# State-space phase of a two-layer network: norm chain, last columns and two of sixteen products with C on other engines

### Which function is being tuned?

```python
xn = x * jax.lax.rsqrt(jnp.mean(x * x, axis=-1, keepdims=True) + EPS) * norm_scale
proj = xn @ in_w + in_b
hidden, gate = jnp.split(proj, 2, axis=-1)
xp = jnp.pad(hidden, ((0, 0), (Kk - 1, 0), (0, 0)))
conv = sum((conv_w[k] * xp[:, k:k + Tlen, :] for k in range(Kk))) + conv_b
conv = jax.nn.silu(conv)
xpj = conv @ xproj_w
ts = xpj[..., :Rr]
Bm = xpj[..., Rr:Rr + Nn]
Cm = xpj[..., Rr + Nn:]
delta = jax.nn.softplus(ts @ dt_w + dt_b)
A = -jnp.exp(A_log)
def step(state, inp):
    h_t, d_t, g_t, B_t, C_t = inp
    dA = jnp.exp(A[None, :, :] * d_t[:, :, None])
    new = dA * state + d_t[:, :, None] * B_t[:, None, :] * h_t[:, :, None]
    y = jnp.einsum('bin,bn->bi', new, C_t) + D * h_t
    return (new, y * g_t)
```

### Which lines change?

Turns 3 and 10 of each half get their product with C from GpSimd, one turn late, from rows of C that the DMA broadcasts from DRAM into two buffers (`cs`) beside those of B; VectorE and the TensorE broadcast of C skip these turns, and TensorE sums them a turn late. The ring of states grows from four to six buffers. The norm chain after the power (five operations on 128x4) goes from VectorE to GpSimd, the copies of the last columns to ScalarE. One increment of a semaphore that nobody waited for is dropped in another phase (not shown).

```diff
@@ -88,7 +88,7 @@
         ssm_dt_b = sb("ssm_dt_b", [P, 2])
         ssm_D = sb("ssm_D", [P, 2])
         ssm_sel1 = sb("ssm_sel1", [96, 32])
-        ssm_rows = nc.dram_tensor("ssm_rows", [2, SSM_N, W], FP32, kind="Internal").ap()
+        ssm_rows = nc.dram_tensor("ssm_rows", [2, 2 * SSM_N, W], FP32, kind="Internal").ap()
         ml_qk_w = sb("ml_qk_w", [P, 2, MH * MQK])
         ml_o_w = sb("ml_o_w", [P, C])
         ml_vk_w = sb("ml_vk_w", [P, C + MH * MQK])
...
@@ -170,7 +170,7 @@
         ssm.update({n: sb("ssm_" + n, shape, dt, region) for n, shape, dt in (
             ("ts", [SSM_R, W], FP32), ("r", [96, W], FP32), ("bc", [96, 2, W], BF16), ("xn2", [P, 2, SUP, C], FP32),
             ("delta", [P, 2, 2, W], FP32), ("du", [P, 2, 2, W], FP32), ("bs", [P, 2, 2, W], FP32), ("dbu", [P, 6, W], FP32),
-            ("st", [P, 4, W], FP32), ("sc", [P, 4, W], FP32), ("yb", [P, 2, NT], FP32))})
+            ("st", [P, 6, W], FP32), ("cs", [P, 2, W], FP32), ("sc", [P, 4, W], FP32), ("yb", [P, 2, NT], FP32))})
         region.close()
         region = ExitStack()
         ml = {n: sb("ml_" + n, shape, dt, region) for n, shape, dt in (
...
@@ -251,11 +251,14 @@
                 "out", "add"))
 
         s_bs = [sem("s_bs0"), sem("s_bs1")]
-        (s_const, s_neg, s_sel, s_rms, s_rpow, s_nb, s_prod, s_evac, s_silu, s_rest, s_mid, s_low, s_ez, s_exp, s_w, s_ln, s_sum, s_delta, s_du,
+        s_cs = [sem("s_cs0"), sem("s_cs1")]
+        s_multp = sem("s_multp")
+        s_last = sem("s_last")
+        (s_const, s_neg, s_sel, s_rms, s_nb, s_prod, s_evac, s_silu, s_rest, s_mid, s_low, s_ez, s_exp, s_w, s_ln, s_sum, s_delta, s_du,
          s_bc, s_sent, s_da, s_dbu, s_scan, s_mult, s_acc, s_y, s_y3, s_out, s_oadd, s_pb) = (sem("s_" + n) for n in (
              "const", "neg",
              "sel",
-             "rms", "rpow", "nb",
+             "rms", "nb",
              "prod", "evac",
              "silu",
              "rest", "mid", "low",
...
@@ -1425,6 +1427,17 @@
 
         PRODUCTS = ["h0", "h1", "c0", "c1", "g0", "g1", "ts", "bc", "dt0", "dt1"]
 
+        ST_RING = 6
+        APART = (3, 10)
+
+        def dve_turns(c, n):
+
+            return c * (SSM_N - len(APART)) + n - sum(a < n for a in APART)
+
+        def apart(c, n):
+
+            return c * len(APART) + APART.index(n)
+
         def product(c, what):
 
             return 22 * (c // 2) + 2 + 10 * (c % 2) + PRODUCTS.index(what)
...
@@ -1437,15 +1450,15 @@
             "tensor": [("h", -1), ("c0", 1), ("c1", 2), ("g", 3), ("ts", 6), ("bc", 7), ("dt", 8), ("result", 10), ("norm", 13)],
             "scalar": [("h", 0), ("c0", 2), ("c1", 3), ("g", 5), ("silu", 6), ("ts", 7), ("xn0", 7), ("bc", 8), ("dt", 9),
                        ("exp", 10), ("ln", 11), ("mid", 11), ("xn1", 12), ("norm", 14)],
-            "vector": [("stats0", 2), ("rms0", 3), ("scale0", 5), ("stats1", 6), ("rms1", 7), ("scale1", 9), ("w", 11), ("result", 13)],
-            "gpsimd": [("y0", 1), ("y1", 2), ("pow0", 3), ("rpow0", 4), ("bias", 5), ("pow1", 7), ("rpow1", 8), ("rest", 9),
+            "vector": [("stats0", 2), ("stats1", 6), ("w", 11), ("result", 13)],
+            "gpsimd": [("y0", 1), ("y1", 2), ("pow0", 3), ("bias", 5), ("pow1", 7), ("rest", 9),
                        ("low", 12), ("sum", 12), ("delta", 13), ("du", 14)]}
         SSM_FIRST = {
             "tensor": ("norm", "h", "c0", "c1", "g", "ts", "bc", "dt"),
             "scalar": ("xn0", "xn1", "norm", "h", "c0", "c1", "g", "silu", "ts", "bc", "dt", "exp", "ln", "mid"),
-            "vector": ("stats0", "rms0", "scale0", "stats1", "rms1", "scale1", "w"),
-            "gpsimd": ("pow0", "rpow0", "pow1", "rpow1", "rest", "low", "sum", "delta", "du")}
-        LN_PIECES = ("stats0", "rms0", "scale0", "stats1", "rms1", "scale1", "pow0", "pow1", "rpow0", "rpow1", "xn0", "xn1", "norm")
+            "vector": ("stats0", "stats1", "w"),
+            "gpsimd": ("pow0", "pow1", "rest", "low", "sum", "delta", "du")}
+        LN_PIECES = ("stats0", "stats1", "pow0", "pow1", "xn0", "xn1", "norm")
         DONE_PIECES = ("result", "bias")
 
         def ssm_order(lane, prep, ahead, front, back):
...
@@ -1497,10 +1510,18 @@
         def ssm_sync(e):
             for c in range(HALVES_S):
                 e.wait_ge(s_evac, product(c, "bc") + 1)
-                e.dma_start(ssm_rows[c % 2], ssm["v0"][0:SSM_N, :]).then_inc(s_sent, 16)
+                e.dma_start(ssm_rows[c % 2], ssm["v0"][0:2 * SSM_N, :]).then_inc(s_sent, 16)
                 e.wait_ge(s_sent, 16 * (c + 1))
                 for g in range(GROUPS):
                     G = c * GROUPS + g
+                    for n in APART:
+                        if n // GROUP != g:
+                            continue
+                        k = apart(c, n)
+                        if k > 1:
+                            e.wait_ge(s_multp, 2 * (k - 1))
+                        e.dma_start(ssm["cs"][:, k % 2, :], row(ssm_rows[c % 2, SSM_N + n]).to_broadcast([P, W])
+                                    ).then_inc(s_cs[k % 2], 16)
                     if G > 1:
                         e.wait_ge(s_dbu, 2 * GROUP * (G - 1))
                     e.dma_start(ssm["bs"][:, G % 2, :, :],
...
@@ -1512,22 +1533,10 @@
             V = nc.vector
 
             def prep(what, c):
-                if what[:-1] in ("stats", "rms", "scale"):
+                if what[:-1] == "stats":
                     i = c * 2 + int(what[-1])
-                if what[:-1] == "stats":
+                    e.wait_ge(s_nb, i)
                     ln_vector_stats(e, i + ln0, i, negate=True)
-                elif what[:-1] == "rms":
-                    e.wait_ge(ln_rstd_done, i + (ln0 + 1))
-                    V.tensor_tensor(D["ms"][:, :], ln_rstd[:, :], ln_rstd[:, :], ALU.mult).then_inc(s_rms, 1)
-                    e.wait_ge(s_rms, i * 4 + 1)
-                    V.tensor_tensor(D["ms"][:, :], D["ms"][:, :], ln_mv[:, :, 1], ALU.mult).then_inc(s_rms, 1)
-                    e.wait_ge(s_rms, i * 4 + 2)
-                    V.tensor_scalar(D["ms"][:, :], D["ms"][:, :], 1e-6, None, ALU.add).then_inc(s_rms, 1)
-                elif what[:-1] == "scale":
-                    e.wait_ge(s_rpow, i + 1)
-                    V.tensor_tensor(ln_rstd[:, :], ln_rstd[:, :], D["ms2"][:, :], ALU.mult).then_inc(s_rms, 1)
-                    e.wait_ge(s_rms, i * 4 + 4)
-                    V.tensor_tensor(ln_nb[:, :], ln_nm[:, :], ln_rstd[:, :], ALU.mult).then_inc(s_nb, 1)
                 elif what == "w":
                     e.wait_ge(s_exp, c + 1)
                     V.scalar_tensor_tensor(D["ez"][:, :, :], D["uz"][:, :, :], 1.0, D["ez"][:, :, :],
...
@@ -1552,22 +1561,28 @@
                     u = c * UNITS + 2 * n + blk
                     e.wait_ge(s_da, u + 1)
                     e.wait_ge(s_dbu, u + 1)
-                    V.tensor_tensor_scan(D["st"][:, u % RING, :], DABANK[u % 3][:, :], D["dbu"][:, u % DBU_RING, :],
+                    back3 = c * SSM_N + n - 3
+                    if back3 >= 0 and back3 % SSM_N in APART:
+                        e.wait_ge(s_multp, 2 * apart(*divmod(back3, SSM_N)) + blk + 1)
+                    if c % 2 == 0 and 2 * n >= RING:
+                        e.wait_ge(s_last, c // 2 * UNITS + 2 * n + blk + 1 - RING)
+                    elif c and 2 * n < RING:
+                        e.wait_ge(s_last, (c + 1) // 2 * UNITS)
+                    V.tensor_tensor_scan(D["st"][:, u % ST_RING, :], DABANK[u % 3][:, :], D["dbu"][:, u % DBU_RING, :],
                                          D["last"][:, 2 * n + blk:2 * n + blk + 1] if c % 2 else 0.0,
                                          ALU.mult, ALU.add).then_inc(s_scan, 1)
                 if n == 0 and c:
                     finish(c - 1)
                 u = c * UNITS + 2 * n
                 e.wait_ge(s_scan, u + 2)
-                if c % 2 == 0:
-                    for blk in range(2):
-                        V.tensor_copy(D["last"][:, 2 * n + blk:2 * n + blk + 1], D["st"][:, (u + blk) % RING, W - 1:W])
-                e.wait_ge(s_bc, c * SSM_N + n + 1)
+                if n in APART:
+                    return
+                e.wait_ge(s_bc, dve_turns(c, n) + 1)
                 for blk in range(2):
                     u = c * UNITS + 2 * n + blk
                     if u >= RING:
                         e.wait_ge(s_acc, u + 1 - RING)
-                    V.tensor_tensor(D["sc"][:, u % RING, :], D["st"][:, u % RING, :], CBANK[:, :], ALU.mult).then_inc(s_mult, 1)
+                    V.tensor_tensor(D["sc"][:, u % RING, :], D["st"][:, u % ST_RING, :], CBANK[:, :], ALU.mult).then_inc(s_mult, 1)
 
             V.memset(D["hp"][:, 0, :, 0:SSM_K - 1], 0.0).then_inc(s_const, 1)
             ssm_order("vector", prep, 0, nothing, back)
...
@@ -1579,15 +1594,23 @@
             G = nc.gpsimd
 
             def prep(what, c):
-                if what[:-1] in ("pow", "rpow"):
+                if what[:-1] == "pow":
```

(66 more changed lines are left out.)

### What does the profiler show before the change?

One profiled execution on the slowest core, in us unless ns is written; L12 is line 12 of the kernel. 1 busy time (PEld: TensorE's weight loads), 2 busy tenths in 40 slices (PEclk: granted clock), 3 DMA queues, 4 the chain that ended last, 5 costly groups with the idle time before them and its releaser, 6 DMA issues. The chain is left out here.

```text
span 2343.5 us, 29358 instructions
## 1 busy us (share of the span) xinstructions
PE 1904.5 (81%) x8108; PEld 1259.1 (54%) x8108; DVE 1637.5 (70%) x3765; ACT 1253.2 (53%) x2153; POOL 1192.1 (51%) x1001
## 2 busy tenths in 40 slices
PE   7779999977899997678787778568896499977888
PEld 5657767745667765223243334246673266555666
DVE  5656676653666675389999899958885445555887
ACT  4446666632666665466465566326663333323665
POOL 1236555540555554467778678825552024332555
PEclk8779999968999998789899899979996679877999
DMA  6023323300323331111111112112330000001223
GB/s 152 1 74 106 105 99 103 99 1 2 119 96 106 104 100 60 46 45 64 64 63 55 55 55 73 63 32 78 90 92 0 0 1 1 1 1 49 86 83 110
DMA packets 82807, 148.31 MB, mean 63 GB/s; under 512 B 14967, under 2 KB 22388, under 8 KB 82676
## 3 DMA queue, kind: packets, MB, share of 16 engines
q1 hardware_dynamic: 82676, 146.79, 19.5%
HBM read 143.07 MB, written 3.67 MB: 63 GB/s over the span
## 5 line engine op out<-in xcount | busy, mean ns | idle before, releaser
L851 POOL TENSOR_TENSOR mlp_hl<-mlp_h,mlp_hh 128x512 fp32r<-128x512 f32 x416 | 535.6, 1289 | 457.5 <-ACT mlp_hh L802 449.0
L867 PE MATMUL bank<-mlp_xh,f_hi 128*128 128x512 f32 x800 | 342.4, 428 | 73.5 <-DVE mlp_h L740 58.6
L802 ACT ACTIVATE mlp_hh<-mlp_h 128x512 fp32r<-128x512 f32 x416 | 261.9, 629 | 251.5 <-PE bank L869 135.6
L1642 POOL TENSOR_TENSOR ssm_dbu<-ssm_du,ssm_bs 128x512 f32<-128x512 f32 x256 | 317.7, 1273 | 33.9 <-DVE ssm_st L1555 33.9
L868 PE MATMUL bank<-mlp_xl,f_hi 128*128 128x512 f32 x800 | 320.9, 401 | 0.0
L728 DVE SCALAR_TENSOR_TENSOR bank<-bank,bu_sb,mlp_sil 128x512 f32<-128x512 f32 x256 | 193.8, 757 | 181.8 <-ACT mlp_sil L814 178.2
L869 PE MATMUL bank<-mlp_xh,f_lo 128*128 128x512 f32 x800 | 320.2, 400 | 0.0
L740 DVE TENSOR_TENSOR mlp_h<-bank,mlp_wb 128x512 f32<-128x512 f32 x384 | 265.6, 692 | 29.9 <-issue 9.7
L1819 PE MATMUL bank<-ssm_sc,ident 128*128 128x512 f32 x512 | 263.5, 640 | 1.0 <-DVE ssm_sc L1570 1.0
L1734 ACT ACTIVATE bank<-ssm_delta,ssm_negA 128x512 f32<-128x512 f32 x256 | 171.4, 687 | 156.2 <-DVE ssm_st L1555 151.4
L867 PEld LDWEIGHTS bank<-mlp_xh,f_hi 128*128 128x128 f32 x800 | 154.4, 193 | 142.7 <-DVE mlp_h L740 86.1
(11 more groups left out here) (406 smaller groups left out, 3495.6 us busy)
## 6 DMA issues: line engine op xcount, KB each, us to landing
mlp_wb<-mlp_rows SPq DMA_DIRECT2D x512, 128.0 KB, 2.9
ssm_bs<-ssm_rows SPq DMA_DIRECT2D x64, 512.0 KB, 3.5
mlp_wb<-mlp_rows SPq DMA_DIRECT2D x128, 256.0 KB, 3.2
X<-in_L_attn_a_x SPq DMA_DIRECT2D x4, 512.0 KB, 5.9
out<-X SPq DMA_DIRECT2D x8, 256.0 KB, 3.5
st<-in_L_ffn_w SPq DMA_DIRECT2D x3, 512.0 KB, 5.0
mlp_rows<-mlp_wT SPq DMA_DIRECT2D x16, 64.0 KB
ssm_in_w<-in_L_attn_a_in_w SPq DMA_DIRECT2D x1, 256.0 KB
```

Source lines behind the costliest of these rows:

```text
L802: nc.scalar.activation(D["hh"][:, b, :], D["h"][:, b, :], ACT.Copy).then_inc(m_hh, 1)
L851: nc.gpsimd.tensor_tensor(D["hl"][:, b, :], D["h"][:, b, :], D["hh"][:, b, :].bitcast(FP32), ALU.subtract).then_inc(m_hl, 1)
L867: nc.tensor.matmul(dst, weights(k, q, 0), hi, start=start, stop=False)
L1642: G.tensor_tensor(D["dbu"][:, u % DBU_RING, :], D["du"][:, c % 2, blk, :], D["bs"][:, g % 2, n % GROUP, :], ALU.mult).then_inc(s_dbu, 1)
```

### How long did it take before?

| what | value |
|---|---|
| median of 3 runs | 2342.99 us |
| profiled execution, its own time | 2345.26 us |
| its span | 2343.5 us |
| VectorE (DVE) busy, 976 to 1538 us | 520.06 of 562.00 us |
| GpSimd (POOL) busy there | 418.93 us |
| ScalarE (ACT) busy there | 315.15 us |
| TensorE (PE) busy there | 425.37 us |
| granted TensorE clock there | 0.93 of full speed |
| DMA share there | 0.17 |
| small product on GpSimd (128x4, line 841, another phase) | 0.199 us |
| same, on VectorE in the norm chain (lines 1521, 1523, 1528, 1530) | 0.50 to 1.65 us |
| GpSimd waits for the bf16 pieces of C from ScalarE (line 1612) | 35.5 us, 7 times |

### Did it help?

Run time went down by 1.1%.

The changed kernel takes 2317.09 us, the median of 4 runs (2313.06 to 2319.63), against 2342.9 us before (the median of four runs, one more than above). The ratio is 0.9892, its 95% interval 0.9873 to 0.9911: about 26 us faster. The profiled execution took 2313.06 us, its span is 2311.3 us.

The account below looks back on a forecast made before the run. VectorE was taken to bound the state-space stretch (busy 520.1 of 562.0 us); shedding about 60 us, less 20 us for scans waiting for GpSimd, gave a gain of about 40 us: 2303 us predicted, between 2287 and 2323.

Parts of the forecast that it names:

- a gain of 40 us: State-space stretch: 60 us leaving VectorE minus 20 us given back for scans waiting for GpSimd, about 40 us gained.
- about 60 us: VectorE, state-space stretch: work and waits shed with the products, the six norm chains and the last-column copies, together about 60 us.
- 19 for the products: VectorE, state-space stretch: 32 of 256 products leave, about 0.6 us each as they overlap, some 19 us.
- 33 for the chain with its waits: VectorE, six norm chains: about 22 us busy and 11.4 us waiting for GpSimd's power would leave.
- 8 for the copies of the last columns: VectorE's copies sit mostly in an existing gap; moving them saves about 0.13 us in each of 64 turns, some 8 us.
- the term of 20: Scans wait for GpSimd, 93% busy and in order, with its products with B delayed: about 20 us given back.
- each microsecond that VectorE sheds for one of time: Stretch from 976 to 1538 us: VectorE bounds it, busy for 520.1 of 562.0 us.
- The rival of the prediction: GpSimd's late products hold back accumulations, buffers, scans: 4 us per 16 moved turns, 64 us, about 2347; slower by over 0.2%: 0.03.

### Why was the prediction right in direction and too high in gain?

**The measured outcome and its main cause.** The kernel went from 2342.9 to 2317.1 us most of all because the norm chain left VectorE. With the chain alone put back, the kernel took 2329.4 us; the part from the first scan to the last product with C took 553.5 us, with the chain on GpSimd 538.7 us, and 560.9 us in the kernel before. Of these 14.8 us, 11.2 lie in the three halves that hold a chain. 4.2 lie in halves without one, two of which ran at a lower granted clock (0.90 and not 0.95), so that the chain's own share of the 22.2 us is about 11. The chain's place in VectorE's order is what cost: at the first step of every second chain VectorE stood for some 3.8 us (11.4 us in three times) for a power that GpSimd could not start before ScalarE had read the old values, then worked 2.6 us on 128x4, and only then began the next scan, whose product with B lay ready. The turn that holds this took 10.2 us with the chain on VectorE and 3.6 us with it on GpSimd. 3.4 us of it came back one turn later, since GpSimd now makes the chain ahead of its next product with B, and 4.6 us in turn 11, in an operation of 128x1024 that is told of below.

**The forecast was a gain of 40 us, the measured one is 26.** The sum was: VectorE sheds about 60 us (19 for the products, 33 for the chain with its waits, 8 for the copies of the last columns), 20 us come back as scans that wait for GpSimd. The 60 us are right: without the 128x1024 operation VectorE's busy time fell by 48.3 us, and 11.4 us of waits for the power went. The step that failed is what comes back, about 38 us. Waits of scans grew by 12 us, 10 of them for the products with B that GpSimd now makes behind the chain; this is the term of 20. But 22.5 us came back in a VectorE operation that the change does not touch (the rounding correction of the logarithm, 128x1024, once per half) and for which the prediction had no term.

**The products were booked at 19 us and gained nothing.** With the two products per half put back on VectorE and all else as changed, this part took 532.5 us, 6.2 us less than with them on GpSimd, and the whole kernel 2312 us, not to be told from 2317. VectorE's busy time is the same in both, 493.7 and 494.1 us: it has 19.9 us less in products and 19.1 us more in one operation of 128x1024 with both inputs in SBUF. That operation waits, while it counts as busy, until GpSimd has a gap, and GpSimd's products around turn 10 had filled the gap. In the mean it took 1.22 us in the kernel before, 4.04 us after, 1.65 us with the products back.

**Nor would the products have been worth 19 us had GpSimd's work cost nothing.** The prediction took each microsecond that VectorE sheds for one of time, because VectorE was busy for 520 of 562 us. It was not so even in the kernel before: with the 9.8 us of the 128x1024 operation left out there, this part fell by 1.5 us. After the change, with that operation left out, it fell by 3.9 of 32.3 us, and VectorE waited for TensorE's sums instead (27.4 us, where it was 9.4), most of it for GpSimd's late products. With the two products made by nobody, it came to 526.4 us, 6.1 us below the kernel in which VectorE makes them. The halves in which no norm chain is made show it best: 65.0 us before, 64.7 after, 65.0 with the products back, 64.7 with the products made by nobody, 64.8 without the 128x1024 operation. What VectorE is spared there it spends on waits for the other engines, and one place is plain: the broadcast of C for turn 4 stands in TensorE's order behind work for the next half. VectorE waited 1.5 us there in the kernel before, and 1.6 us, with 0.9 us more ahead of the scans, when the product of turn 3 was taken from it. From the scan of turn 3 to that of turn 6 it took 12.57 us with that product and 12.35 us without.

**The copies were sized right, as far as the trace tells.** A turn of a first half went from 3.69 us (a scan at 1306.07, the next at 1309.76) to 3.56 us (1302.50 and 1306.06). That is 0.13 us in each of 64 turns, about 8 us. No run had the copies alone put back; with the chain back but copies and products moved the part was 7.4 us shorter than before, which fits 8 us for the copies and nothing for the products. But the granted clock was 0.91 there and 0.93 before, so that this is argued and not shown.

**The rival of the prediction came, at a seventh of its size.** It held that late products on GpSimd would cost VectorE 4 us in each moved turn, 64 us. VectorE's waits for TensorE's sums came to 9.4 us, and all of them stand two turns after a moved one: 8.6 us in turn 5 of the eight halves, 0.8 us in turn 12 of one. In the kernel before, such waits (10.9 us) lay in turns 4 and 12. Part of the price is there even when nobody makes the products: in the last half, in which nothing is prepared, VectorE waited about 1 us for the late sum after each moved turn, nearly all that the turn had saved.

**What stays open.** Which wait of a half without a chain is worth most. GpSimd's last pieces for the next half are not it any more: with an addition of 2.5 us left out of them such a half fell from 64.7 to 64.1 us, and VectorE then had no wait left at the change of halves. It still waited 2.6 us in turn 4, 0.5 us in turn 11 and 2.2 us inside the 128x1024 operation. Two of these relieved together were not tried, nor was a fifth buffer for the products, nor another place for the 128x1024 operation with the products on GpSimd.

### What carries over to other kernels?

An engine that is busy for 93% of a stretch is not yet the one whose work is worth its full price: leave one of its operations out, and see what of it comes back as time, before moving work off it. What was worth most here were small steps that hang on another engine's answer and stand, in order, ahead of large work that is ready. And before work goes to GpSimd, look for VectorE operations with both inputs in SBUF near its new place, since they can wait for GpSimd's gaps. A result that comes a turn late also needs a buffer more, or the turns behind it wait for it.

### What did the runs show of the hardware?

- A VectorE operation of 128x1024 with both inputs in SBUF that began while GpSimd ran instructions back to back was not let in between them but waited for GpSimd's gap, in all seven cases: 5.93 us for one that takes 1.22 us alone, ending 1.08 us after GpSimd's run of instructions ended. A gap of 0.17 us was enough to let it in, and then GpSimd's next instruction took 1.93 instead of 1.15 us. The trace counts the waiting as busy.
- Operations of 128x4 with both inputs in SBUF were mostly let in between two such GpSimd instructions: one that began 0.06 us after the first of two instructions of 1.26 us ended with it, after 1.22 us. Three of ten had to wait for the second too and took 2.28 us.
- So products of 128x4, which took 0.16 us on VectorE where GpSimd was idle, took 0.50 to 1.65 us there in the mean in the scan part, and 0.20 us on GpSimd. Only the power takes 1.0 us on GpSimd for four columns.
- Scans and products with one input in PSUM kept their durations to 2 ns under 47 us more of GpSimd's work (1209 ns and 684 ns in the mean, 1209 and 682 before).
